# Key gram, key norms and scores of the next step made at the end of a turn, in a delta-rule decoder layer

## The diff under test

The key gram (TensorE), the key norms and AT (VectorE) of step s+1 are made in turn s, for every step and not for step 0 alone: the gram between the last merge and the projection of the values, the norms ahead of the scan, AT behind the scan and ahead of the gating of step s-1.

```diff
@@ block.tensor, one(f, b, c, a)
                 if f is not None:
-                    if f.it > 0:
-                        gram(f, 0)
                     gram(f, 1)
                     turn_queries(f)
...
                 if b is not None:
                     merge64(b)
                 if a is not None:
-                    if a.it == 0:
-                        gram(a, 0)
+                    gram(a, 0)
                     project(a, 2)
                 if b is not None:
                     solve(b)
@@ block.vector, one(f, b, c, a)
                 if c is not None:
                     variance(f, c)
-                if f is not None and f.it > 0:
-                    key_norms(f)
-                    scores(f, 0)
                 if f is not None and f.it == 1:
                     scores(f, 1)
...
                 if a is not None:
                     taps(a, 1)
-                    if a.it == 0:
-                        key_norms(a)
+                    key_norms(a)
                     scan(a)
-                    if a.it == 0:
-                        scores(a, 0)
+                    scores(a, 0)
                 if b is not None:
                     gate_out(b)
```

## What the kernel has to compute

```python
q = l2norm(q) * K ** -0.5; k = l2norm(k)            # 16 key heads, 32 value heads, K = V = 128
for t in range(128):                                # for each sequence and value head
    S = S * exp(g[t])
    delta = (v[t] - k[t] @ S) * beta[t]
    S = S + outer(k[t], delta)
    o[t] = q[t] @ S
x = o * silu(z)
x = x * rsqrt(mean(x * x) + 1e-6) * (1 + norm_weight)
out = x @ W_out
```

## The kernel as it stood

| what | us |
|---|---|
| median of 3 runs | 332.7 (332.37 to 335.56) |
| the profiled execution, its own time | 331.81 |
| its span on the slowest core (core 6) | 330.1 (the others 314.6 to 329.0) |
| TensorE busy | 290.6 (88%) |
| VectorE busy | 221.5 (67%) |
| ScalarE busy | 168.1 (51%) |
| GpSimd busy | 115.7 (35%) |

### One profiled run, no edit

One profiled execution on the slowest core, in us unless ns is written; L12 is line 12 of the kernel. 1 busy time (PEld: TensorE's weight loads), 2 busy tenths in 40 slices (PEclk: granted clock), 3 DMA queues, 4 the chain that ended last, 5 costly groups with the idle time before them and its releaser, 6 DMA issues. The chain is left out here.

```text
span 330.1 us, 9144 instructions; the slowest of 8 cores (314.6 to 330.1 us)
## 1 busy us (share of the span) xinstructions
PE 290.6 (88%) x3578; PEld 238.1 (72%) x3578; DVE 221.5 (67%) x572; ACT 168.1 (51%) x455; POOL 115.7 (35%) x301
## 2 busy tenths in 40 slices
PE   7874987689996999997999999999999997998983
PEld 6763665569775887886688788878877777886752
DVE  0469499659990999599429966993997342042683
ACT  1541487325851486266515943782585274222733
POOL 8022386074507251852361336505712720000000
PEclk9999899569997999999799999999999998589999
DMA  6247661391129113811552146218111220000000
GB/s 149 97 91 250 167 220 24 54 298 16 21 48 296 20 18 72 268 23 30 134 206 28 20 120 212 29 25 297 39 27 23 66 33 4 2 0 0 3 0 32
DMA packets 60075, 28.58 MB, mean 87 GB/s; under 512 B 40800, under 2 KB 55552, under 8 KB 60032
## 3 DMA queue, kind: packets, MB, share of 16 engines
q1 hardware_dynamic: 59440, 27.80, 31.9%
q10 hardware_dynamic: 592, 0.20, 0.3%
HBM read 25.72 MB, written 2.26 MB: 85 GB/s over the span
## 5 line engine op out<-in xcount | busy, mean ns | idle before, releaser
L988 DVE SCALAR_TENSOR_TENSOR conv<-bank,taps_w,conv 128x254 f32<-128x254 f32 (+2 forms) x192 | 77.1, 472 | 4.8 <-ACT conv L778 4.6
L464 PE MATMUL bank<-xT,w_in 128*128 128x256 f32 x256 | 65.8, 403 | 5.6 <-DMA w_in<-L_attn_W_qkvz 3.9
L417 POOL TENSOR_TENSOR prod<-blk,inv 64x15 f32<-64x15 f32 (+7 forms) x120 | 32.2, 268 | 93.1 <-DMA blk<-a_scratch 84.3
L464 PEld LDWEIGHTS bank<-xT,w_in 128*128 128x128 f32 x256 | 48.3, 198 | 13.5 <-DMA w_in<-L_attn_W_qkvz 4.3
L778 ACT ACTIVATE conv<-bank,taps_w 128x256 f32<-128x256 f32 x62 | 25.9, 468 | 44.4 <-PE bank L464 44.4
L419 POOL TENSOR_TENSOR inv<-inv,prod 64x15 f32<-64x15 f32 (+7 forms) x120 | 35.8, 298 | 9.4
L469 PE MATMUL bank<-w_in,xT 128*128 128x512 f32 x64 | 33.0, 641 | 0.5 <-DVE conv L988 0.5
L646 PE MATMUL bank<-wo,xgT 128*128 128x256 f32 x128 | 29.7, 385 | 0.3 <-ACT xgT L834 0.3
L392 POOL TENSOR_TENSOR diag<-ident,beta 128x1024 f32<-128x1024 f32 x8 | 15.2, 1896 | 37.2 <-DVE W L998 34.9
L791 ACT ACTIVATE mixed<-conv 128x512 f32<-128x512 f32 x32 | 20.0, 626 | 15.0 <-DVE conv L988 14.9
L646 PEld LDWEIGHTS bank<-wo,xgT 128*128 128x128 f32 x128 | 23.7, 190 | 3.7 <-ACT xgT L834 0.5
(11 more groups left out here) (195 smaller groups left out, 534.6 us busy)
## 6 DMA issues: line engine op xcount, KB each, us to landing
w_in<-L_attn_W_qkvz SPq DMA_DIRECT2D x16, 512.0 KB, 7.3
w_in<-L_attn_W_qkvz SPq DMA_DIRECT2D x16, 256.0 KB, 4.4
egb<-eg_scratch SPq DMA_DIRECT2D x16, 256.0 KB, 7.0
wo<-L_attn_W_out SPq DMA_DIRECT2D x8, 512.0 KB, 7.4
a_scratch<-AT SPq DMA_DIRECT2D x32, 32.0 KB, 2.0
U<-u_scratch SPq DMA_DIRECT2D x32, 32.0 KB, 2.1
w2s<-L_ffn_w SPq DMA_DIRECT2D x1, 704.0 KB, 9.1
w1s<-L_ffn_w SPq DMA_DIRECT2D x1, 640.0 KB, 7.4
```

The costliest lines, as they stand in the source:

```text
L417: pool.tensor_tensor(pr, col, row, ALU.mult).then_inc(inv_step, 1)
L464: last = nc.tensor.matmul(bank[j % 2][:, i * TOK:(i + 1) * TOK], w_in[f.par][:, k, tile_of(j, i), :], xT[:, k, :], start=(k == 0), stop=(k ...
L988: dve.scalar_tensor_tensor(out=z[:, seqs, s:T], in0=y[:, seqs, 0:T - s], scalar=taps_w[:, TAPS - 1 - s, ch:ch + 1], in1=z[:, seqs, s:T], o ...
```

## On the chip

Run time went up by 4.5%.

The kernel takes 346.98 us (median of 4 runs, 342.24 to 356.33) against 332.95 us before (median of 4). The ratio is 1.0449, with a 95% interval of 1.0247 to 1.065. Ratios and intervals in this document leave out executions in which the cores of one die showed a lower granted clock and took longer (two of the four of the kernel after), so they are not the quotient of the medians.

A forecast was written before the change was run, and what follows sets the result against it. Bound by TensorE's queue and, at the turn's end, by VectorE's work into the output gating. Six turns at 2.6 us give 15.6, less 2 us: 332.7 + 13.6 = 346 us, range 339 to 351.

The forecast's parts named there:

- nothing ahead of the gating is free: At the turn's end, VectorE idles only 0.22 us before the output gating, so work put there delays it, by 2.9 us.
- the chain behind the gating: Output's squares, roots, scaling of xg and copy of T follow the gating with only 0.3 us of slack, moving with it.
- The rival: Squares and roots have more slack; only the vanished 4.3 us wait counts: about 328.5 us. Faster by over 1%: chance 0.05.
- TensorE's wait for the SiLU of the new keys: Gram behind merge64 waits for the SiLU: a hole of about 1.2 us, beside VectorE's delay and not added.
- TensorE's share: On TensorE, a hole of about 1.2 us at the turn's end, and one gram less at the next turn's head.
- The growth of a turn: Each repeated turn grows by about 2.9 - 0.3 = 2.6 us; six such turns give 15.6 us.
- VectorE's added work: Key norms and AT ahead of the gating need 3.1 us more on VectorE, from 1.43 and 1.66 us at the turn's head.
- the second turn: It has no output to turn, so it was spared, within the 2 us taken off for it and the last steps.
- the last steps: Diagonal blocks' inverse starts some 6 us earlier, but TensorE had weights to turn meanwhile; shares the 2 us taken off.

## Afterwards

### Why the prediction was right, and where it was off

The main cause: the change puts work ahead of the output gating on both engines that lead into it (the key norms and AT, the decayed and scaled gram of the keys, on VectorE; the key gram itself on TensorE), and the gating starts a chain (squares and roots on ScalarE, scaling of xg and copy of T on VectorE, then the turning of the output on TensorE) that sets the length of a turn. The gating comes 2.7 us later, counted from the last merge, 0.3 us is given back, and the undisturbed turn (one that TensorE spends at 2.4 GHz) goes from 29.4 to 31.8 us. These rows show the last merge in the kernel before, with the gating at 146.44 us, and in the kernel after, with the gating at 154.65: 6.50 us against 9.17.

```profile
139.94 1.14 PE L603 MATMUL bank<-U,X 64*64 64x64 f32 x16
```

```profile
145.48 1.14 PE L603 MATMUL bank<-U,X 64*64 64x64 f32 x16
```

Point by point:

- The prediction held that nothing ahead of the gating is free, and this was right. It was read from one number: VectorE had been idle only 0.22 us before it. With the change VectorE goes from the last AT product into the gating with no idle time.
- The prediction gave the chain behind the gating only 0.3 us of slack, and this was right. From the gating to the turning of the output 10.04 us passed before and 9.76 after, though TensorE lost a gram there and its wait for L. Taking ScalarE's two table loads out of each turn (square roots replaced by squares) shortened that stretch to 8.76 us and the turn from 31.8 to 30.7 us, so the chain does bind. The rival, that the vanished wait for L (the blocks that the first merges need) is all that counts, fell: the 4.3 us of that wait did go, but VectorE's wait for the roots rose from 1.6 to 18.7 us in all and TensorE got one of 3.9 us for the copy of T.
- The prediction did not add TensorE's wait for the SiLU of the new keys, a hole of 1.2 us, to VectorE's delay, and this was right. With VectorE as changed and the gram moved behind the projection, so that it waited for nothing, the turn stayed at 31.8 us.
- TensorE's share was read too small. The prediction counted the hole of 1.2 us and booked the gram as one fewer at the head of the turn. It left out that the gram's own time of about 1 us had moved ahead of the gating, on TensorE's path through solve and read-out. With the gram alone made early, and norms and AT where they had been, the turn was 31.5 us: 2.1 of the 2.4 us. The hole was 1.3 of that (30.2 us with the gram behind the projection), the gram's own time 0.8 to 0.9, and with the gram behind the read-out the turn was 29.4 us again (median 29.8). So two paths of nearly equal length led into the late gating, and easing one of them gives 0.3 us or nothing. Easing both, with the gram behind the projection and AT behind the gating in time that VectorE spends waiting for the roots, brought the turn to 30.1 us and the kernel to 335.7 us, a ratio of 1.011 to the kernel before.
- The growth of a turn, forecast at 2.6 us, was a little large; 2.4 us was measured between the shortest turns and 2.2 between the medians. The term at fault is VectorE's added work: norms and AT were put at 3.1 us, as they ran at the head of the turn, and took 2.8 us at the new place (1.26 and 1.57).
- The prediction spared the second turn, as it has no output to turn. It was not: from the first merge of its step to that of the next it took 32.0 us instead of 29.2 (median of the cores). The first gating came 3.7 us later; what makes the 0.8 us between the two was not followed.
- The prediction expected the last steps to gain hardly anything from diagonal blocks' inverses that start earlier, and this was right. The last turn took 24.3 to 24.4 us before and 24.2 to 24.5 after on cores that had the low clock for 10.2 us of it, and 25.1 to 26.1 us in both on cores that had it for 13.7. Its 1.0 us less in the median is that difference in clock, not the change. The turn ahead of it stayed at 26.4 us.

That the sum of 346 us met 347.0 within 1 us is in part luck, for the too large turn and the second turn, wrongly spared, nearly cancel: 6 x 2.6 - 2 = 13.6 against five turns of 2.2 us, 3.7 us ahead of the first gating and 1.0 us less at the end. The measured median also lies between runs that spread from 342 to 356 us.

What the change bought was slack in the wrong places. AT was written out 0.1 us after the gating had started, where it had been 6.7 us after it; the diagonal blocks' inverse and the loads of the next weights, which SyncE issues behind it, all started earlier. The first row is SyncE's first load of weights in a turn of the kernel before, with the gating at 117.08; the second is the same in the kernel after, with the gating at 118.38.

```profile
129.47 1.97 SPq L264 DMA_DIRECT2D w_in<-L_attn_W_qkvz  x4
```

```profile
122.69 1.96 SPq L264 DMA_DIRECT2D w_in<-L_attn_W_qkvz  x4
```

Before, the weights of one step could come late: between 100 and 225 us TensorE waited for them on five of the eight cores, 0.5 to 3.0 us in all on each, and in the kernel after on none. The undisturbed turns of the kernel before scatter from 29.4 to 31.6 us, those after only from 31.8 to 32.2. How much of this the earlier loads make was not tried alone; the longest undisturbed turn before, 31.6 us, had another cause, 2.1 us in which TensorE stood still ahead of its merge products without a wait that the profile shows.

The Trainium skill, page "Perfetto Trace Analysis", section "Identifying Performance Opportunities", advises to find the most-contended engine by its occupancy (TensorE by the busy share of its weight loads or by its useful work), then the gaps between its slices and the semaphores they wait for. Here occupancy alone says little: TensorE's busy share fell from 88% to 86%, and that of its weight loads from 72% to 70%, while the kernel grew by 4.5%. The gaps do tell it, and they are small (1.20, 0.34, 0.84 us in a turn), so it takes the whole circle of waits to see which of them add up.

### What to carry to other kernels

In a software pipeline of in-order engines, find the instruction from which the longest circle of waits starts, and look at the idle time just ahead of it on every engine that leads into it: work moved ahead of it costs its full time beyond that idle time, while the place that it left gives back only the slack there. If two engines lead into it with nearly the same delay, undoing the move on one of them brings little or nothing, so test both alone and both together before blaming either. Work that need not be ready at once belongs behind that instruction, in the time that its engine will spend waiting.

### What the runs showed of the hardware

A table load of ScalarE took 1.28 us, and the root followed right behind it: in one turn of the kernel after the load starts at 123.80 and the root at 125.09. ScalarE's instruction ahead of the load ended at 123.78. The Trainium skill, page "ScalarE: Activation LUTs", section "What ACT_TABLE_LOAD costs", gives 1283 ns for the load, with which the trace agrees, and a drain of about 1380 ns with every switch; no such time lies ahead of the load or between the load and the root here, and this switch cost 1.29 us.

Seven of the 40 turns of the kernel after had a stretch at TensorE's low clock, 1.2 GHz, and took 35.8 us in the median, and four of the 40 before, 33.6 us. Not all of that is the clock. One such turn is that from 118.38 to 154.65 on core 5, 36.3 us instead of 31.8. The columns of the view are the window, its length, busy time and count of TensorE's matmuls and weight loads, VectorE, ScalarE and GpSimd, granted clock, DMA share and GB/s.

```profile
130.90:138.40 7.50, 7.48 (x34) 5.90 (x35) 3.38 (x6) 0.63 (x1) 6.09 (x19) 0.56 0.28 91
```

In this window the clock was at the low level for some 6.6 of the 7.5 us (an estimate from the mean of 0.56). The 16 matmuls of the output projection fell into it and took 6.51 us, where they took 3.72 us in a turn of the kernel before at 2.4 GHz. Here is that row of the kernel before, and then that of the kernel after. Ahead of the latter TensorE stood still for 1.10 us, from 129.8 on; the clock fell at about 130.7 (its mean from 130 to 131 us was 0.86):

```profile
129.11 3.72 PE L646 MATMUL bank<-wo,xgT 128*128 128x256 f32 x16
```

```profile
130.92 1.01 PE L566 MATMUL bank<-T,AT 32*32 32x32 f32 x15 [1.10 <-issue]
...
131.86 6.51 PE L646 MATMUL bank<-wo,xgT 128*128 128x256 f32 x16
```

Three more of the seven turns, of 35.8 to 37.1 us, had a longer stand of TensorE, 3.3 to 4.1 us, ahead of its merge products, and it began before the clock fell. It is marked "issue", so the profile shows nothing that the engine waited for, and its cause is open. This row is that of core 5, in a turn of 35.8 us:

```profile
164.86 0.30 PE L556 MATMUL bank<-U,L 32*32 32x16 f32 x7 [3.27 <-issue]
```

The last three had a mean granted clock of 0.95 and no such stand, and took 32.9 to 33.0 us: 1.2 us more than an undisturbed turn. There the clock fell 0.6 to 0.8 us after TensorE's wait of 1.20 us for the SiLU of the new keys had ended; the undisturbed turns have that wait too, so whether it has a part in the fall is open. So a long turn with a low mean clock need not be long because of the clock, and the idle time ahead of the fall has to be looked at first.

Which core such turns fall on changes from run to run, and the time is that of the slowest core; the interval on the whole time is wide (2.5% to 6.5%), while the shortest turn of the kernel after is the same to 0.1 us on all of its cores.
